# Sorting the routed rows of a mixture-of-experts layer in units of 32 rows instead of 64, with four experts per row tile

## What was changed

The unit is 32 rows, so that a tile holds four units and the worst case needs 40 tiles. A tile's gate and up product is four matmuls for each half, each with 32 stationary columns, and the down product four. The first unit's weights are read in Wf; those of the second and third are copied by VectorE and ScalarE, and those of the fourth by DMA from Wf, issued by SyncE. The loop handles four pairs a turn instead of two. A pair's result is stored with one transfer. The table of rows is stored among the last eight experts' loads. The copies start after the last fold.

```diff
-GR = P // 2
-GSHIFT = GR.bit_length() - 1
-NP = (TOKENS * K1 - E1) // GR + E1
-NT = -(-NP // 8) * 4
-NP = 2 * NT
+GR = P // 4
+NT = -(-((TOKENS * K1 - E1) // GR + E1) // 16) * 4
+PUNROLL = 4
+TABLE_AT = 2
...
+        wG = sb("wG", [P, 4, 3, 2 * I1], stack=late)
+        wD = sb("wD", [P, 4, 3, C], stack=late)
...
-            with eng.Fori(0, (pairs - PSKEW) // 2) as i:
-                first = experts(i * 4 + lo, hi - lo + 4) if experts else None
-                for q in range(2):
-                    iteration(i * 2 + q, q, first, lo)
+            with eng.Fori(0, (pairs - PSKEW) // PUNROLL) as i:
+                first = experts(i * 2 * PUNROLL + lo, hi - lo + 2 * PUNROLL) if experts else None
+                for q in range(PUNROLL):
+                    iteration(i * PUNROLL + q, q, first, lo)
...
-            sp.wait_ge(G["rows"], T)
-            sp.dma_start(table, rows[:].rearrange("p (t c) -> p t c", t=T)).then_inc(tabled, 16)
-            rows_out(NT0, NT, ysb)
+            for q in range(NRAW):
+                if q == TABLE_AT:
+                    sp.wait_ge(G["rows"], T)
+                    sp.dma_start(table, rows[:].rearrange("p (t c) -> p t c", t=T)).then_inc(tabled, 16)
+                load_expert(E1 - NRAW + q, q)
+
+            def step(stage, n, b, first):
+                m = NT0 + 2 * n
+                if stage == "W":
+
+                    for u in range(2):
+                        sp.wait_ge(RW["tG"], m + u - 3)
+                        sp.dma_start(wG[:, 2 * b + u, 2, :], Wf[:, bass.ds(first[u][0], 2 * I1)]).then_inc(ld_g[2 * b + u], 16)
+                elif stage == "D":
+                    for u in range(2):
+                        sp.wait_ge(RW["tY"], m + u - 3)
+                        sp.dma_start(wD[:, 2 * b + u, 2, :], Wf[:, bass.ds(first[u][0] + 2 * I1, C)]).then_inc(ld_d[2 * b + u], 16)
+                else:
+                    sp.wait_ge(RW["tYe"], m + 3)
+                    sp.dma_start(sorted_y[bass.ds(n * 2 * P, 2 * P), :].rearrange("(a p) c -> p a c", a=2),
+                                 ysb[:, 2 * b:2 * b + 2, :]).then_inc(st_y[2 * b], 16)
+
+            sp.wait_ge(RT["experts"], 2)
+            sp.wait_ge(G["fold"], E1 + 2)
+            row_pair_order(sp, step, (("W", 3), ("D", 1), ("O", 0)), first_columns(L1, mybir.EngineType.SP, 3), "WD")
...
-                            s_.activation(wD[:, 2 * b + u, :], Wf[:, bass.ds(first[u] + 2 * I1, C)], ACT.Copy
-                                          ).then_inc(G["wD"], 1)
+                            for r in range(2):
+                                ins = s_.activation(wD[:, 2 * b + u, r, :], Wf[:, bass.ds(first[u][r] + 2 * I1, C)], ACT.Copy)
+                            ins.then_inc(G["wD"], 1)
...
-                            v.tensor_copy(wG[:, 2 * b + u, :], Wf[:, bass.ds(first[u], 2 * I1)]).then_inc(G["wG"], 1)
+                            for r in range(2):
+                                ins = v.tensor_copy(wG[:, 2 * b + u, r, :], Wf[:, bass.ds(first[u][r], 2 * I1)])
+                            ins.then_inc(G["wG"], 1)
...
+                dve.wait_ge(G["fold"], E1 + 2)
...
-                                for r, w in enumerate((Wf[:, bass.ds(first[u] + h * I1, I1)],
-                                                       wG[:, 2 * b + u, h * I1:(h + 1) * I1])):
+                                for r, w in enumerate([Wf[:, bass.ds(first[u][0] + h * I1, I1)]] + [
+                                        wG[:, 2 * b + u, r, h * I1:(h + 1) * I1] for r in range(3)]):
                                     ins = mm(S2h[u][r * GR:(r + 1) * GR, h * I1:(h + 1) * I1],
                                              rT[:, u, h * P + r * GR:h * P + (r + 1) * GR], w, start=True, stop=True)
...
-                            for r, w in enumerate((Wf[:, bass.ds(first[u] + 2 * I1, C)], wD[:, 2 * b + u, :])):
+                            for r, w in enumerate([Wf[:, bass.ds(first[u][0] + 2 * I1, C)]] + [
+                                    wD[:, 2 * b + u, r, :] for r in range(3)]):
                                 ins = mm(b7[r * GR:(r + 1) * GR, u * C:(u + 1) * C], rdT[:, u, r * GR:(r + 1) * GR], w,
                                          start=True, stop=True)
```

More of the change, by code:

```diff
@@ L122, in __init__ @@
         self.place = sb("place" + n, [P, 2, K * T], F16)
-        self.ended = sb("ended" + n, [P, E])
-        self.te_col = sb("te_col" + n, [P, 1])
+        self.halves = -(-self.parts // P)
+        self.ended = sb("ended" + n, [P, self.halves, E])
+        self.te_col = sb("te_col" + n, [P, self.halves])
         self.te = sb("te" + n, [1, self.parts], I32)
@@ L268, in build @@
         f0w.close()
+        late = ExitStack()
+        wG = sb("wG", [P, 4, 3, 2 * I1], stack=late)
+        wD = sb("wD", [P, 4, 3, C], stack=late)
+        late.close()
         rawx = sb("rawx", [P, NRAW, WEXP])
@@ L314, in build @@
         ysb = sb("ysb", [P, NOUT, C])
-        wG = sb("wG", [P, 4, 2 * I1])
-        wD = sb("wD", [P, 4, C])
         S2 = ctx.enter_context(nc.psum_tensor("S2", [P, 1024], F32))
@@ L367, in build, with uses @@
             "chain", "sel", "rank", "tile_eq", "tile_hot", "row_hot", "token_mm", "tokens", "te_col", "experts")}
+        ld_g = [sem(f"ld_g{n}") for n in range(4)]
+        ld_d = [sem(f"ld_d{n}") for n in range(4)]
+        def uses(n, b):
+            return (n // 2 + 1) * 16 if isinstance(n, int) else (n - b) * 8 + 16
         ld_in = [sem(f"ld_in{n}") for n in range(NIN)]
@@ L398, in attention_order, with first_columns @@
                         step(stage, k + lag, (k + lag) % 2)
-        def first_columns(L, engine, part):
+        def first_columns(L, engine, part, per=1):
             def experts(n, count):
                 _, first = nc.values_load_multi_w_load_instructions(
-                    L.te[0:1, bass.ds(part * L.NT + n, count)], engines=[engine], min_val=0,
+                    L.te[0:1, bass.ds(n * per + part * L.NT, count * per)], engines=[engine], min_val=0,
                     max_val=(L.E - 1) * L.width,
@@ L430, in row_tile_order, with row_pair_order @@
                 iteration(k, k % 4, first, 0)
-        def row_pair_order(eng, step, lags, experts=None, by_expert=()):
+        def row_pair_order(eng, step, lags, experts=None, by_expert=(), per=1):
             pairs = NT // 2
@@ L445, in iteration @@
                     if not isinstance(k, int) or 0 <= k + lag < pairs:
-                        own = ([first[2 * (k2 + lag) + u - base] for u in range(2)],) if s in by_expert else (
+                        at = 2 * (k2 + lag) - base
+                        own = ([first[(at + u) * per:(at + u + 1) * per] for u in range(2)],) if s in by_expert else (
                             (None,) if experts else ())
@@ L502, in _, with load_expert @@
                 sp.dma_start(rawx[:, e, :], a["wexp"][e]).then_inc(ld_exp[e], 16)
-            with sp.Fori(1, E1 // NRAW) as i:
-                for q in range(NRAW):
[L505 to L508, removed]
-            sp.wait_ge(G["rows"], T)
-            sp.dma_start(table, rows[:].rearrange("p (t c) -> p t c", t=T)).then_inc(tabled, 16)
-            rows_out(NT0, NT, ysb)
+            def load_expert(e, q):
+                sp.wait_ge(G["fold_mm"], e - NRAW + 2)
+                sp.dma_start(rawx[:, q, :], a["wexp"][bass.ds(e, 1)].rearrange("e p c -> (e p) c")
+                             ).then_inc(ld_exp[q], 16)
+            with sp.Fori(1, E1 // NRAW - 1) as i:
+                for q in range(NRAW):
+                    load_expert(i * NRAW + q, q)
+            for q in range(NRAW):
[20 more added lines that the diff above has]
+            row_pair_order(sp, step, (("W", 3), ("D", 1), ("O", 0)), first_columns(L1, mybir.EngineType.SP, 3), "WD")
             with sp.Fori(0, T) as t:
@@ L627, in fetch_rows @@
                                          ).then_inc(ld_in[n % NIN], 16)
-                for n in range(NOUT):
+                for n in range(0, NOUT, 1 if L is L0 else 2):
                     pool.wait_ge(st_y[n], 16 * ((n0 + L.NT) // NOUT + 1))
@@ L836, in f1 @@
                 row_pair_order(act, step, (("G", 2), ("D", 1), ("X", 3), ("R", 1)),
-                               first_columns(L1, mybir.EngineType.Activation, 1), "D")
+                               first_columns(L1, mybir.EngineType.Activation, 1, 2), "D", 2)
                 def shared(t, start=False):
@@ L949, in slots @@
                 c.step(v.tensor_tensor_scan(L.ntf[:, 1, :], ones[:, 0:E], L.ntf[:, 0, :], 0.0, ALU.mult, ALU.add))
-                v.tensor_scalar(L.ended[:], L.ntf[:, 1, :], consts[:, CO_TOK:CO_TOK + 1], None, ALU.is_le)
+                for j in range(L.halves):
+                    v.tensor_scalar(L.ended[:, j, :], L.ntf[:, 1, :], consts[:, CO_TOK + j:CO_TOK + j + 1], None, ALU.is_le)
                 c.step(v.tensor_tensor(L.ntf[:, 2, :], L.ntf[:, 1, :], L.ntf[:, 0, :], ALU.subtract))
@@ L1264, in step @@
```

(29 more changed lines are left out.)

## The computation

```python
logits = xf @ gate_w.T                       # 1024 x 32
tw, ti = jax.lax.top_k(jax.nn.softmax(logits, axis=-1), K)      # K = 4
tw = tw / (tw.sum(-1, keepdims=True) + 1e-20)
rg = xf @ Rg.T                               # 1024 x 128
ru = xf @ Ru.T
def expert_fn(Ug_e, Cg_e, Uu_e, Cu_e, Ud_e, Cd_e, w_e, rg, ru):
    g = jax.nn.silu(rg @ Ug_e.T @ Cg_e.T)    # 176 wide
    u = ru @ Uu_e.T @ Cu_e.T
    rd = g * u @ Rd.T                        # 128 wide
    return w_e[:, None] * (rd @ Ud_e.T @ Cd_e.T)
# y = sum over the 32 experts, plus a shared expert
```

## Baseline

| | |
|---|---|
| time, median of 3 | 472.97 us |
| profiled execution | 472.5 us, span 470.7 us |
| TensorE busy | 399.2 us (85%) |
| VectorE, ScalarE, GpSimd busy | 283.3, 201.7, 205.0 us |
| DMA queue of the SyncE transfers | 44.06 MB, 26.9% of 16 engines |
| last fold copied into Wf by ScalarE | begins 315.70, takes 0.46 us |
| store of the row table | chain: from 306.02, 7.61 us |
| first transposes of a gathered tile | 317.95 us |
| first gate and up matmul | 319.69 us |
| last copy of a result pair (ysb) | 419.78 us, 0.70 us |
| attention's matmuls of 34 columns, each with a load of 64 | x512, 18.8 us busy |

### Its profile

How to read it: one execution, slowest core, us unless ns; L and a number is a source line. 1 busy time by engine, 2 the same in 40 slices (tenths; PEclk the granted TensorE clock), 3 DMA queues, 4 the chain that set the end, 5 groups by cost and what they waited for, 6 DMA issues and landing times.

```text
span 470.7 us, 10124 instructions
## 1 busy us (share of the span) xinstructions
PE 399.2 (85%) x3254; PEld 313.8 (67%) x3255; DVE 283.3 (60%) x710; ACT 201.7 (43%) x461; POOL 205.0 (44%) x202
## 2 busy tenths in 40 slices
PE   0768887578999998986998799998999999989692
PEld 0336665477989987654886577766777777757571
DVE  4678986693666636355776316914666666634574
ACT  1227784311444411226555366555555455523220
POOL 2277926845434116822320210446444444207773
PEclk9999998978999988568999999999999999999897
DMA  8980000202344345207500278963444444523443
GB/s 290 331 354 2 3 2 1 91 0 57 104 120 112 88 137 192 74 24 271 206 1 1 52 218 269 386 227 93 134 132 129 123 124 123 105 91 100 125 128 94
DMA packets 29315, 60.19 MB, mean 128 GB/s; under 512 B 5430, under 2 KB 18958, under 8 KB 28902
## 3 DMA queue, kind: packets, MB, share of 16 engines
q1 hardware_dynamic: 23526, 44.06, 26.9%
q0 software_dynamic: 5760, 15.74, 13.2%
HBM read 47.20 MB, written 12.58 MB: 127 GB/s over the span
## 4 chain that ended last, share of the span: by engine, by line
PE 65%; DVE 13%; POOL 6%; DMA 6%; ACT 4%; issue 4%; SPq 1%; ACTq 0%; DVEq 0%; POOLq 0%
PE S L1666 7%; PE b L1619 6%; PE b L1687 4%; PE b L1678 4%; POOL got L635 4%; PE b L1416 3%; PE b L1657 3%; PE T L1402 3%; PE S L1393 2%; PE S L1475 2%; PE S L1477 2%; PE S L1476 2%; PE T L1673 2%; PE b L1475 2%; PE b L1477 2%
## 5 line engine op out<-in xcount | busy, mean ns | idle before, releaser
L635 POOL DMA_INDIRECT got<-sorted_y,slot x48 | 46.7, 973 | 51.1 <-DMA sorted_y<-ysb 18.9
L625 POOL DMA_INDIRECT rin<-row_table,token_of x48 | 45.8, 955 | 50.5 <-PE b L1657 37.5
L1619 PE MATMUL b<-rawx 128*128 128x176 f32 (+1 forms) x192 | 40.3, 348 | 1.1 <-ACT Asf L788 0.7
L380 POOL TENSOR_TENSOR Kbd<-kT,consts_sb 128x1024 f32<-128x1024 f32 x14 | 26.6, 1901 | 25.6 <-PE S L1393 25.6
L1619 PEld LDWEIGHTS b<-rawx 128*128 128x128 f32 x192 | 29.2, 189 | 9.0 <-ACT Wf L794 5.7
L625 POOL DMA_INDIRECT r_in<-row_table,token_of x24 | 22.9, 952 | 28.1 <-PE b L1564 25.0
L1666 PE MATMUL S<-Wf,rT 128*64 x192 | 33.8, 319 | 1.1 <-ACT rT L827 1.1
L1666 PE MATMUL S<-wG,rT 128*64 128x176 f32 x192 | 33.8, 319 | 0.0
L558 POOL TENSOR_TENSOR wlo<-w_sb,whi 128x745 fp32r<-128x745 f32 x16 | 28.1, 1772 | 9.5 <-DVE xn_all L890 4.1
L1258 DVE COPY hT<-T 88x512 f32<-88x512 f32 x24 | 16.5, 687 | 24.8 <-PE T L1673 24.8
L539 POOL TENSOR_TENSOR root<-root,halves 128x1 f32<-128x1 f32 (+6 forms) x10 | 9.8, 983 | 44.6 <-DVE root L883 44.5
(11 more groups left out here) (277 smaller groups left out, 1130.0 us busy)
## 6 DMA issues: line engine op xcount, KB each, us to landing
rawx<-in_wexp SPq DMA_DIRECT2D x32, 496.0 KB, 5.1
sorted_y<-ysb SPq DMA_DIRECT2D x48, 128.0 KB, 1.8
w_sb<-in_w SPq DMA_DIRECT2D x8, 745.0 KB, 18.3
sorted_y<-r_y SPq DMA_DIRECT2D x24, 128.0 KB, 1.7
V<-in_vbd SPq DMA_DIRECT2D x2, 1088.0 KB, 12.2
V<-in_vbd SPq DMA_DIRECT2D x1, 2176.0 KB, 8.2
X<-in_x SPq DMA_DIRECT2D x1, 1024.0 KB, 6.9
row_table<-xn_all SPq DMA_DIRECT2D x1, 1024.0 KB, 5.1
```

The source lines that it names most:

```text
L380: return engine.tensor_tensor(Kbd[:, p, :].rearrange("p (b h k) -> p b h k", b=4, h=KG), kT[:, col(t, C)].rearrange("p (b k) -> p b k", b= ...
L625: g.indirect_dma_start(dst[:, n % NIN, :], None, row_table[:, :], bass.IndirectOffsetOnAxis(ap=L.token_of[:, n:n + 1], axis=0)).then_inc(l ...
L635: g.indirect_dma_start(dst[:, t % NGOT, k * C:(k + 1) * C], None, sorted_y[0:L.NT * P, :], bass.IndirectOffsetOnAxis(ap=L.slot[:, k * T + ...
L1619: ins = mm(bank[:, lo:lo + n], rawx[:, slot, o:o + R1], rawx[:, slot, o + R1:o + R1 + n], start=True, stop=True)
```

## Measured

| | before | after |
|---|---|---|
| first comparison, median of 4 | 473.05 us (472.6 to 473.91) | 472.04 us (467.46 to 480.25) |
| second comparison | 472.96 us (463.38 to 476.02) | 476.83 us (467.29 to 480.82) |
| third comparison | 472.66 us (463.73 to 477.3) | 479.50 us (479.06 to 482.33) |
| all at the higher clock | 464.68 us (463.38 to 466.0), 13 executions | 467.98 us (467.29 to 469.6), 4 executions |
| all at the lower clock | 473.91 us (471.87 to 477.3), 31 executions | 479.18 us (474.62 to 482.33), 16 executions |

The executions of each kernel fall into two groups by time and TensorE's mean granted clock (before: 0.966 to 0.969 and 0.931 to 0.950; after: 0.946 to 0.951 and 0.908 to 0.934), and a difference between two kernels is read within one group.

A forecast was written before the change was run, and what follows sets the result against it. The prediction took TensorE in the second layer's expert stage as the bound. Its sum was 473.0 - 16.4 (four pairs fewer) + 2 (late gathers or copies) + 0.3 (last store) = 458.9, say 459 us, range 454 to 467 us.

The forecast's parts named there:

- TensorE bounds the stage: Second layer's expert stage: TensorE has no idle time, busy for 40.00 of 40 us.
- a pair would still take 4.1 us: Pair stage: four groups of 32 columns run side by side on TensorE, so a pair of row tiles keeps 4.1 us.
- The issue of a load and a matmul in 37 ns: TensorE, pair stage: four loads and four matmuls in about 148 ns, 37 ns for each load with its matmul, just fits.
- four pairs fewer would save 16.4 us: Pair stage: four pairs fewer at 4.1 us each, -16.4 us.
- I allow 2 us for late gathers or copies: Pair stage: allowance of +2 us, with transfers the tight part at 280 instead of 126 GB/s.
- The bandwidth itself: Pair stage transfers: 0.62 MB more a pair; DMA share rises from 0.43 to 0.82, or 0.95 scaled by packets.
- The copies fit: Pair stage: VectorE gains two wG copies a pair (0.33 us), ScalarE two wD (0.36); both stay under four fifths busy.
- The early store of the row table: "from -1 to +1 us": Before the pair stage: early table store gains little, as the first wG transfer waits for the folds; -1 to +1 us.
- The 0.3 us for the larger last store: End of the pair stage: the last result store, twice as large, adds 0.3 us.
- The strongest way to the other side: Pair stage: transfers saturate at about 220 GB/s, a pair takes 5.2 us, 20 pairs 104 us, kernel 477 us; slower: chance 0.06.

## Review

### Why the prediction was wrong

Main cause: the pair stage, the stretch in which the tiles' expert products run, should have become 16.4 us shorter and did not, since the weights of each tile's fourth unit come late. SyncE has to do everything for them in turn: store the last result, load a turn's table entries into registers (3.1 us), issue each transfer (0.5 us), and then the transfer takes 3 to 5 us. At one turn of the loop this chain ran for 9.8 us; TensorE had other work for 6.8 of them and stood still for 2.9, and behind that gap its granted clock was 0.50 for a while. With the register loads taken out of the loop and the transfers kept, the pair stage took 92.5 instead of about 100.2 us, and the kernel 460.57 against 467.98 us (both at the higher clock). With the transfers' bytes cut to an eighth and the loads kept, the stage took 93.9 us. So loads (7.7 us) and transfers (6.3 us) share the loss of 16.5 us; which has the larger part is not shown, as three traces of the changed kernel differ by 2.8 us.

- **That TensorE bounds the stage and that a pair would still take 4.1 us was right.** Undisturbed pairs of the kernel after are 4.09 us apart (397.16 to 401.25), and the 480 gate and up matmuls with copied weights, in three groups of 32 columns, are busy for 31.4 us, the 160 of the fourth group for 30.9 us, so four run at once. The Trainium skill, "TensorEngine Tiling (Array Packing)", section "Tiling Modes", lists four 128x32 tiles that work at the same time; the trace agrees. The issue of a load and a matmul in 37 ns fitted as well.
- **That four pairs fewer would save 16.4 us was right as work, wrong as time.** The stage was 100.1 us with 24 pairs and 101.4, 98.6 and 100.5 us with 20, in three traces. 20 pairs at 4.09 us and the 1.9 us that 24 such pairs leave of the 100.1 make 83.7 us, so 16.5 us came back. About 11 us of them are added idle time of TensorE (13.2, 11.4 and 11.3 us in the stage, against 1.1 before). About 6 us are longer busy time for the same work (88.2, 87.2 and 89.3 us, against 82.5 for 20 of the 24 pairs before), at a granted clock of 0.97, 0.97 and 0.94 in place of 1.00. Gaps also break up the overlap of matmuls; how much of the 6 us that is, is not shown.
- **The step that failed: "I allow 2 us for late gathers or copies".** It should have been 16.5 us. It weighed the transfers by bandwidth alone. What was left out is SyncE's own time and order. Its register load of 12 values is not among the busy times and was given no term, though VectorE's load of four values in the kernel before already took 0.97 us at each turn. SyncE also waits for the last result's copy before it stores it and only then asks for the next weights: 15.5 us in 15 waits. Whether the transfers would land in time if they were issued ahead of that store was not tried.
- **The bandwidth itself was half a concern.** The DMA share in the stage was 0.68 to 0.74 in the mean, under the 1.01 of the folds. But in half-microsecond slices from 340 to 400 us the engines were at 90% or more in 51 of 120, and with fewer bytes the stage was 6.3 us shorter, so a mean share hides that transfers delay each other.
- **Why the load is slow.** It depends on its first entry: on VectorE and SyncE a value cost 69 to 137 ns in the loop at a multiple of four, elsewhere 225 to 301 ns. SyncE's 12 values from entry 122 took 2.7 to 3.3 us. Started two entries earlier, with 14 values, the load took 1.45 to 1.91 us, and the kernel 472.95 us against 479.50 us (both at the lower clock). That this is an alignment of 16 bytes was not tried with other offsets.
- **"The copies fit" holds only at two copies a tile on each engine.** With two, VectorE's wG copies ended no more than 1.9 to 3.5 us of TensorE's idle time, in three traces, and none with SyncE's register loads taken out of the loop. With the transfers given up and three copies each, the kernel took 492.64 us; VectorE's register load, 24 values from an entry that isn't a multiple of four, took 5.9 us at each turn. With two pairs a turn it was 3.25 us, twice as often, and 485.82 us. Whether the third copy fits once the loads are short is open.
- **The early store of the row table: "from -1 to +1 us" was a little too good, and its numbers were off.** Before the change the folds' last matmul ended at 316.56 us and the last copy into Wf at 317.45 us, not at about 316.2. That is half a microsecond ahead of the first transposes, as in the kernel after, so an earlier gather had nothing to give. The first gate matmul came 2.2 us behind that copy before and 3.7 us after, as it now waits for SyncE's first register load (0.94 us) and then for the first wG transfer (2.27 us): +1.4 us. The 0.3 us for the larger last store didn't show: from the last result copy to the issue of the last output store it is 48.8 us in both.
- **A term that was missing: 3.1 us at the very end.** The last output store was issued 2.1 us ahead of the end of the span before (468.59 of 470.7), and 5.2 us ahead after (468.64 of 473.8); all nine traces of the changed kernel and its variants have 5.1 to 5.2 us. Behind the 1.7 us or so of that store's transfer no engine or transfer in the views shows work. The cause was not tested.
- **The sum with measured terms:** 473.0 - 16.4 + 16.5 + 1.4 + 3.1 = 477.6 us; the changed kernel took 479.18 us in the median at the lower clock, to which the 473.0 us belongs. The strongest way to the other side named 477 us, a time that came about, but by a stage of 104 us in which the transfers saturate at 220 GB/s. The stage took 98.6 to 101.4 us, and 220 GB/s is not the limit: with the register loads out of the loop the transfers moved 259 GB/s from 340 to 380 us, where the changed kernel moved 214.

### What to carry to other kernels

When work is handed to an idle queue, write down that queue's whole serial chain: what it waits for, register loads, the issue of each transfer and the flight, and set it against the period of the consumer; a share of busy time or bandwidth doesn't show it. A queue that works in order and stores the last result before it asks for the next inputs puts all of this behind the consumer; asking first is the thing to try, and wasn't tried here. Read register loads in the trace ahead of a change that adds some, and start them at a multiple of four table entries.

### What the runs showed of the hardware

**Register loads.** Time by first entry in the table (4 bytes an entry), from the loads of the source line in each trace:

| load | first entry | values | us | ns a value |
|---|---|---|---|---|
| TensorE, loop, kernel after | 0, 8, ... | 12 | 0.85 to 0.96 | 71 to 80 |
| VectorE, loop, kernel after | 52, 68, ... | 16 | 1.1 to 1.35 | 69 to 84 |
| ScalarE, loop, kernel after | 44, 60, ... | 16 | 1.0 to 1.8 | 64 to 112 |
| SyncE, loop, moved start | 120, 128, ... | 14 | 1.45 to 1.91 | 104 to 137 |
| SyncE, loop, kernel after | 122, 130, ... | 12 | 2.7 to 3.3 | 228 to 272 |
| SyncE, loop, two pairs a turn | 122, 126, ... | 8 | 1.9 to 2.4 | 242 to 301 |
| VectorE, loop, three copies, two pairs a turn | 58, 70, ... | 12 | 2.8 to 3.4 | 231 to 284 |
| VectorE, loop, three copies, four pairs a turn | 58, 82, ... | 24 | 5.4 to 6.0 | 225 to 249 |
| SyncE, ahead of the loop, kernel after | 120 | 6 | 0.94 | 157 |
| SyncE, one load for the whole stage | 120 | 12 | 0.96 | 80 |
| VectorE, ahead of the loop, three copies | 40 | 18 | 1.81 | 101 |
| SyncE, behind the loop, moved start | 152 | 8 | 0.53 | 67 |
| SyncE, behind the loop, kernel after | 154 | 6 | 1.63 to 1.69 | 272 to 282 |

VectorE and SyncE are seen at both rates, so it isn't the engine. The count seems to matter too: in these rows, from a first entry that is a multiple of four, 8, 12 and 16 values took 67 to 84 ns each on SyncE and VectorE, but 6, 14 and 18 values 101 to 157 ns, and six took longer than eight. So a load may be cheapest when its count is a multiple of four as well; no run changed that alone. In the kernel before, VectorE's 4 values from entries 54, 58, ... took 0.97 us, 242 ns each: the slow rate was there to be read. The Trainium skill, "DMA: Bandwidth & Descriptors", section "Latency and other measured facts", gives a floor of about 600 ns for such a load. The measurement decides here: TensorE's shortest took 338 ns in the kernel before, and most of the other engines' loads are over 600 ns by far.

**The clock.** Gaps on TensorE can cost more than their length. In the profiles, TensorE stood idle for 0.83 us ahead of the first gate matmul before, and for 2.53 us after; the first pair's gate matmuls then took 1.41 us before and 2.84 us after (318.39 to 321.23), and the granted clock of these matmuls was 1.00 before and 0.50 after, the lower of its two levels, 1.2 instead of 2.4 GHz. Behind the gap at the turn of the loop, too, the granted clock was 0.50 from 352.59 to 354.00 and 0.52 from 354.00 to 355.70; from 342.84 to 352.59 TensorE had been busy for 6.81 of 9.75 us.
